# Layer 0's first wave taken by two pairs of batches behind attention, and its routing ahead of the second wave's scaling

## The chip, the cores and the metric

The kernel runs on one core of a Trainium2 chip. The metric is the device time of one execution in microseconds (us), lower is better; it is shown as the median of several runs. Engines are named TensorE (PE, with its weight load PEld), VectorE (DVE), ScalarE (ACT), GpSimd (POOL) and SyncE (SP). Each works through its own queue in order; semaphores carry what one waits for from another.

## The reference

Eight batches `b` of 128 tokens of width 128 go through two layers with attention over a context of 77 rows. The change lies in layer 0:

```
a   = attention(bit_linear(layernorm(x)), bit_linear(ctx))     # 16 query heads on 8 key heads
a   = layernorm(a) * gamma + beta                               # "mid"
x   = x + tanh(g0) * bit_linear(a, wo)                          # rms norm, rounding to 8 bits, product
t   = layernorm(x);  cw = top2(softmax(t @ router))             # 2 of 8 experts for each token
x   = x + tanh(g1) * sum_e cw[e] * (silu(t @ w1[e]) @ w2[e])
```

`bit_linear` divides a row by its root mean square, scales by 127 over its largest magnitude, rounds, and multiplies by weights rounded to -1, 0, 1. Layer 1 has plain attention and a dense block whose weights are mixed for each batch.

## The kernel before

The whole program is written out by hand: for each engine one sequence of calls, so the order of the source is the order of that engine's queue. The batches form two waves (`WB` = 4 batches each).

**Attention in layer 0** runs over 16 steps (a batch's two halves of the heads) and three more for the tail (`LOOP` = 19, `i` = 0 to 18). In a step TensorE does `scores(i)`, a turn of the maxima in odd steps, `scores_for_max(i + 3)`, the turn of the outputs of batch (i - 3)/2 in odd steps, `values(i - 1)`, and then what `beside` gives. VectorE shifts the queries, takes the maxima, divides the outputs and calls its own `beside`; ScalarE takes the exponentials and copies out of PSUM.

**What follows attention** ("post"), for wave 0: `post_batch(b)` on VectorE in steps 3, 5, 7, 9 gives each batch's mean and variance; with the fourth, GpSimd takes the reciprocal root (`inverse_root(("mid0", 0))`); `post_scaled(0)` in step 10 (`POST_STEP + 1`) scales four batches; ScalarE sums squares (`squares_post(0)`, step 11); GpSimd takes the next root; `post_scales(0)` in step 12 works out scales; `post_quantised(0)` in step 13 rounds in two passes over four batches; TensorE turns them (`turn_post0(0)`, step 14), ScalarE copies them, TensorE multiplies by `wo` in step 15 (`post0_half`); VectorE adds to `x` and takes statistics of each pair (`experts_half`, step 15), normalises (`experts_norm_half`, steps 16, 17); TensorE turns the pairs (`turn_experts_half`, steps 17, 18). An idle product stands in step 18.

**Experts.** Then TensorE multiplies by the router (`route(0)`) and goes through all eight experts for wave 0 and the first two for wave 1: `expert_out(n)` and `hidden(n + 2)` alternate. ScalarE's silu stands between `hidden(n)` and `expert_out(n)`. Wave 1 passes "post" beside this: `post_scaled(1)` on VectorE ahead of `route(0)`, ScalarE's `squares_post(1)` directly ahead of the first two silus, `turn_post0(1)` in the middle of `expert_out(1)`, `turn_experts(1)` behind `expert_out(2)`, `route(1)` in `expert_out(3)`, and in `expert_out(4)` `count_slots`, the products from which VectorE works out (`place_slots`) to which row of DRAM each token of wave 1 goes for its two chosen experts.

**GpSimd's queue** has behind that: eight indirect DMAs that scatter the rows (`slots_in`), then `inverse_root(("q1", 0))`, the root for layer 1's first queries. VectorE's `queries_norm(0)` needs it, and TensorE's `turn_queries(1, 0)` needs that, directly behind the last expert. Then come layer 1's first scores, the expert tiles of wave 1 (`tile_turn`, ...), attention of layer 1 and the dense block.

PSUM is held in rings: `t` and `o` with two buffers, `a` and `s` with one. A buffer is opened again only when its reader is done. The lines that say where ScalarE stands behind attention are

```
attention(0, beside_layer0)
act.wait_ge(sem("scaled_bq"), 1)
act.activation(spare[:, :], tg[:, 0:2], ACT.Silu)
squares_post(1)
hidden(0)
hidden(1)
```

Of the kernel before, what the change touches and what calls it, by code (L numbers as in the profile page):

```python
# [10 lines left out]
ALU = mybir.AluOpType  # L11
# [63 lines left out]
NORMS = ["ctx0", ("q0", 0), ("q0", 1), ("mid0", 0), ("rms0", 0), ("moe0", 0), ("moe0", 1), ("mid0", 1), ("rms0", 1), ("moe", 1),  # L75
# [12 lines left out]
POST_STEP = 2 * (WB - 1) + TURN_O  # L88

# [8 lines left out]
def build(nc, io):  # L98
    ctx = ExitStack()
    with ctx:  # L100
# [185 lines left out]

        def flat(v):
            return v.rearrange("t b d -> t (b d)")
# [9 lines left out]
        def _(pe):  # L298
# [144 lines left out]
            def attention(layer, beside):  # L443
                for i in range(LOOP):
# [23 lines left out]
            def turn_post0(w):  # L468
                pe.wait_ge(sem("lin_post0"), w + 1)
                turn_wave(("post0T", w), lin[:, w, :, :])  # L470

            def post0(w):
                wait_read(pe, ("post0T", w))
                product(("post0", w), "t",
                        lambda p: [(p[:, k * TOK:(k + 1) * TOK], linT[:, tokens(b)], w0q[:, Z_O:Z_ALL])
                                   for k, b in enumerate(batches(w))])

            def post0_half(half):
                wait_read(pe, ("post0T", 0))
                product(("post0_half", half), "t",  # L480
                        lambda p: [(p[:, k * TOK:(k + 1) * TOK], linT[:, tokens(2 * half + k)], w0q[:, Z_O:Z_ALL])
                                   for k in range(2)])
# [135 lines left out]
            def beside_layer0(i):  # L618
# [25 lines left out]
            def beside_expert(n):  # L644
                if n == 1:
                    turn_post0(1)
                if n == 3:
                    route(1)
                if n == 4:
                    count_slots()  # L650

            for n in range(EXPERTS):
                expert_out(n, beside_expert)
                if n == 1:
                    post0(1)
                if n + AHEAD < EXPERTS:
                    hidden(n + AHEAD)
                if n == 2:
# [1120 lines left out]
```

## Time and profile before

| what | value |
|---|---|
| median of 3 runs | 231.96 us (231.88 to 232.4) |
| the profiled execution's own time | 232.75 us |
| its span, first to last instruction | 230.9 us |
| TensorE busy | 212.4 us, 92% of the span |
| VectorE busy | 137.6 us, 60% |
| ScalarE busy | 111.4 us, 48% |
| GpSimd busy | 47.3 us, 20% |

The span is what the trace shows; the profiled execution's time lies 1.85 us above it and 0.79 us above the median of the runs. Times of instructions count from the start of the span. Busy time does not count instructions that only wait or issue a DMA. Layer 0's attention ends at about 78 us, its experts at 118.57 us, layer 1 fills the rest.

### The profile page before, as it was taken

The page shows a single profiled execution, that of the slowest core. Times are in us where ns is not written, and L with a number is a line of the kernel's source. Part 1 is how long each engine was busy: PE and PEld are TensorE (multiplying, and loading weights), DVE is VectorE, ACT ScalarE, POOL GpSimd, SP SyncE. Part 2 cuts the span into 40 slices and gives each one's busy share as a digit, 9 for nine tenths or more (in the row PEclk, how much of TensorE's full clock was granted, in tenths as well). Part 3 has the DMA queues.
Part 4 walks back from the last instruction along what each step waited for, and adds up shares of the span by engine and source line. Part 5 has one row for each costly group of instructions (what it writes and reads, how often), then busy time and mean ns, then how long its engine had stood idle before and what let it go on. Part 6 is the DMA issues. An engine that isn't in the chain of part 4 may idle for free.

```text
span 230.9 us, 5020 instructions
## 1 busy us (share of the span) xinstructions
PE 212.4 (92%) x1835; PEld 162.3 (70%) x1835; DVE 137.6 (60%) x457; ACT 111.4 (48%) x257; POOL 47.3 (20%) x76
## 2 busy tenths in 40 slices
PE   0797999999998899999999999989999998999895
PEld 0673667576677668777685996656656776899894
DVE  5688766566887788577565233647735355555311
ACT  4588385453544643247724664444344545003362
POOL 1702000023303231017640004731300112040000
PEclk9999999999999999999999999999999999999999
DMA  6999940000000232003875321100000000020011
GB/s 196 290 362 424 380 138 3 0 3 0 3 0 4 18 24 16 0 1 119 276 220 172 106 69 46 49 26 0 0 4 3 0 0 3 1 91 3 13 37 45
DMA packets 25791, 18.16 MB, mean 79 GB/s; under 512 B 11566, under 2 KB 22942, under 8 KB 25511
## 3 DMA queue, kind: packets, MB, share of 16 engines
q1 hardware_dynamic: 25255, 16.79, 24.1%
q0 software_dynamic: 512, 1.05, 1.4%
q8 instruction: 15, 0.25, 0.4%
q14 instruction: 9, 0.07, 0.1%
HBM read 14.24 MB, written 3.28 MB: 76 GB/s over the span
## 4 chain that ended last, share of the span: by engine, by line
PE 81%; DVE 9%; ACT 3%; DMA 3%; issue 2%; SPq 1%; POOL 0%; ACTq 0%; DVEq 0%
PE ps_s L310 19%; PE ps_a L310 17%; PE ps_o L427 10%; PE ps_t L303 8%; PE ps_t L310 8%; PE ps_o L534 7%; PE ps_o L310 4%; PE ps_t L747 3%; DMA const<-in_const 3%; PE ps_o L571 2%; DVE mx L1288 2%; PE ps_s L316 2%; DVE st L1209 1%; DVE lin L1274 1%; ACT q L938 1%
## 5 line engine op out<-in xcount | busy, mean ns | idle before, releaser
L1025 ACT ACTIVATE p<-ps_s 103x768 f32<-103x768 f32 x32 | 25.9, 811 | 33.0 <-PE ps_s L310 33.0
L1288 DVE TENSOR_REDUCE mx<-ps_a 128x8 f32<-128x616 f32 x30 | 23.9, 797 | 17.8 <-PE ps_a L310 17.5
L427 PE MATMUL ps_o<-p,vm 103*36 103x128 f32 x384 | 27.1, 277 | 0.0
L427 PEld LDWEIGHTS ps_o<-p,vm 103*36 103x36 f32 x384 | 18.9, 112 | 8.6 <-issue 7.4
L534 PEld LDWEIGHTS ps_o<-moe,p 128*128 128x128 f32 x160 | 19.4, 192 | 3.8 <-issue 3.3
L534 PE MATMUL ps_o<-moe,p 128*128 128x128 f32 x160 | 20.0, 276 | 0.0
L1188 ACT ACTIVATE q<-ps_o,mb 128x128 f32<-128x128 f32 x32 | 9.1, 368 | 21.5 <-PE ps_o L310 14.9
L854 POOL TENSOR_SCALAR nin<-mv 128x2 f32<-128x2 f32 (+2 forms) x15 | 3.2, 214 | 66.6 <-DVE mv L1212 59.9
L855 POOL TENSOR_TENSOR rstd<-nin,neghalf 128x4 f32<-128x4 f32 (+3 forms) x18 | 15.9, 881 | 1.5
L938 ACT ACTIVATE linT<-ps_t 128x128 f32<-128x128 f32 (+2 forms) x26 | 9.8, 379 | 12.5 <-PE ps_t L303 12.5
L310 PE MATMUL ps_s<-q,kblk 64*103 64x128 f32 x192 | 14.4, 282 | 0.5 <-ACT p L1025 0.5
L310 PE MATMUL ps_s<-q,mw 64*103 64x128 f32 x192 | 14.5, 283 | 0.0
L310 PEld LDWEIGHTS ps_s<-q,kblk 64*103 64x103 f32 x192 | 11.3, 165 | 3.5 <-issue 3.0
L1435 DVE SCALAR_TENSOR_TENSOR x<-ps_o,cw,x 128x128 f32<-128x128 f32 x40 | 11.2, 343 | 3.8 <-PE ps_o L534 3.6
L310 PEld LDWEIGHTS ps_s<-q,mw 64*103 64x103 f32 x192 | 11.1, 165 | 2.3 <-issue 1.8
L918 POOL DMA_INDIRECT mid<-slots_out,slot_u x8 | 7.9, 984 | 23.3 <-DMA slots_out<-y 21.3
L310 PE MATMUL ps_a<-mw,q 64*128 64x308 f32 x60 | 11.2, 449 | 1.5 <-DVE mx L1288 1.4
L1297 DVE TENSOR_TENSOR q<-ps_t,q 128x256 f32<-128x256 f32 x16 | 6.8, 424 | 9.4 <-PE ps_t L303 9.2
L310 PE MATMUL ps_a<-kblk,q 64*128 64x308 f32 x60 | 11.3, 453 | 0.9 <-DVE mx L1288 0.6
L1033 ACT ACTIVATE oT<-ps_o 128x256 f32<-128x256 f32 x16 | 6.1, 384 | 10.0 <-PE ps_o L427 10.0
L310 PE MATMUL ps_a<-linT,moe 128*128 128x512 f32 x20 | 9.5, 597 | 0.0
L747 PE MATMUL ps_t<-mw,q 128*128 128x128 f32 x64 | 8.5, 278 | 1.0 <-DVE mw L1690 0.7
(218 smaller groups left out, 422.2 us busy)
## 6 DMA issues: line engine op xcount, KB each, us to landing
tw<-in_tw SPq DMA_DIRECT2D x2, 2048.0 KB, 12.3
mw<-in_moe SPq DMA_DIRECT2D x13, 256.0 KB, 3.2
moe<-in_moe SPq DMA_DIRECT2D x2, 1024.0 KB, 9.3
slots_in<-mw SPq DMA_DIRECT2D x1, 832.0 KB, 16.5
x<-in_x SPq DMA_DIRECT2D x1, 512.0 KB, 6.0
base<-in_base SPq DMA_DIRECT2D x2, 256.0 KB, 5.4
slots_out<-mw SPq DMA_DIRECT2D x1, 512.0 KB, 18.0
slots_out<-p SPq DMA_DIRECT2D x8, 64.0 KB, 2.1
```

The source lines that it names most:

```text
L303: ins = pe.transpose(dst, src, ident[0:n, 0:n])
L310: ins = pe.matmul(out, lhsT, rhs, start=True, stop=True)
L427: ins = pe.matmul(o[64 * r:64 * r + VW, a * TOK:(a + 1) * TOK], vm[layer][:, b, c, a, r, :], p32[0:CH, n % PRING, r, c * TOK:(c + 1) * TOK ...
L534: ins = pe.matmul(p[:, k * D:(k + 1) * D], hT[:, n % 2, c, k * TOK:(k + 1) * TOK], moe2[:, n % E0, c, :], start=(c == 0), stop=(c == CK0 - 1))
L747: ins = pe.matmul(p[:, 0:D], uT[:, b % 2, c, :], mw[:, 1, b, c * D:(c + 1) * D], start=(c == 0), stop=(c == CK1 - 1))
L855: pool.tensor_tensor(rstd[0:p, i, 0:n], nin[0:p, i, 0:n], neghalf[0:p, 0:n], ALU.pow).then_inc(sem("rstd"), 1)
L918: pool.indirect_dma_start(mid[:, pick, k, :], None, slots_out, bass.IndirectOffsetOnAxis(slot_u[:, pick * WB + k:pick * WB + k + 1], 0)).t ...
L938: act.activation(dst, src, ACT.Identity, bias=bias, scale=scale).then_inc(bank_free(key), 1)
L1025: act.activation(p32[0:CH, n % PRING, :, :], bank(key)[0:CH, :, 0:NC * TOK], ACT.Exp).then_inc(bank_free(key), 1)
L1188: ins = act.activation(uT[:, b % 2, c, :], bank(("u", b))[:, c * TOK:(c + 1) * TOK], ACT.Gelu_apprx_tanh, bias=mb1[:, c, b:b + 1])
L1288: dve.tensor_reduce(mx[:, b % 3, a, :].rearrange("t (r c) -> t r c", r=SIDES)[:, :, 32:32 + HG], bank(key)[:, :, 0:KEYS].rearrange("t r (h ...
L1435: ins = dve.scalar_tensor_tensor(out=x[:, b, :], in0=bank(("y", n))[:, k * D:(k + 1) * D], scalar=cw[:, w, k, e:e + 1], in1=x[:, b, :], op ...
```

## The change

Wave 0 no longer passes "post" as four batches. A table `POSTS` names three groups, batches 0 and 1, 2 and 3, and 4 to 7, and all "post" functions take a group. The first group is scaled in step 6, squared in 7, rounded in 8 and turned in 12; the second is scaled in 10, squared in 11, rounded in 12 and turned in 13. The products by `wo` come in steps 13 and 14, the statistics with them, the normalising in 14 and 15, the turns for the experts in 16 and 17 (each ahead of `values_by_key`); the idle product is gone. GpSimd has one more root of each kind, the first two ahead of clearing `vm1`.

Behind attention, VectorE does `route(0)` ahead of `post_scaled` of wave 1 (now group 2); its scales and rounding come behind `add_expert(0)`. The rest of wave 1's way comes one expert later: `turn_post0(2)` in `expert_out(2)`, `turn_experts(1)` behind `expert_out(3)`, `route(1)` in `expert_out(4)`, `count_slots` in `expert_out(5)`. ScalarE's `squares_post(2)` stays ahead of the two silus.

```diff
 
 Z_Q, Z_K, Z_V, Z_O, Z_ALL = 0, 256, 384, 448, 576
 
-NORMS = ["ctx0", ("q0", 0), ("q0", 1), ("mid0", 0), ("rms0", 0), ("moe0", 0), ("moe0", 1), ("mid0", 1), ("rms0", 1), ("moe", 1),
+NORMS = ["ctx0", ("q0", 0), ("q0", 1), ("mid0", 0), ("rms0", 0), ("mid0", 1), ("rms0", 1), ("moe0", 0), ("moe0", 1),
+         ("mid0", 2), ("rms0", 2), ("moe", 1),
          ("q1", 0), ("q1h", 0), ("q1h", 1), *(("ffn1", m) for m in range(len(GROUPS)))]
 NORM_FORM = {"ctx0": (1.0 / D, 1e-6), "q0": (1.0 + 1e-6, 1e-11), "mid0": (1.0, 1e-5), "rms0": (1.0 / D, 1e-6),
...
+POSTS = [(0, 2), (2, 2), (4, 4)]
+SCALED_AT, SQUARES_AT, QUANT_AT, POST_TURN = [6, 10], [7, 11], [8, 12], [12, 13]
 
 Q1_BACK, Q1_MAKE = [3, 6], [5, 9]
...
                         scores_for_max(layer, i + AHEAD_A)
-                    if layer == 0 and i == POST_STEP + 6:
-                        pe.wait_ge(sem("w0q"), 3)
-                        for half in range(2):
-                            post0_half(half)
...
 
-            def turn_post0(w):
-                pe.wait_ge(sem("lin_post0"), w + 1)
...
+            def turn_post0(u):
+                pe.wait_ge(sem("lin_post0"), u + 1)
+                first, n = POSTS[u]
+                turn(("post0T", u), "t",
+                     lambda p: [(p[:, k * TOK:(k + 1) * TOK], lin_of(first + k), 128) for k in range(n)])
+
+            def post0(u):
+                pe.wait_ge(sem("w0q"), 3)
+                wait_read(pe, ("post0T", u))
...
                     keys0(K0_LATE.index(i), 1)
-                if i == POST_STEP + 5:
-                    turn_post0(0)
+                if i in POST_TURN and i > POST_TURN[0]:
+                    post0(POST_TURN.index(i) - 1)
+                if i in POST_TURN:
+                    turn_post0(POST_TURN.index(i))
+                if i == POST_TURN[1] + 1:
+                    post0(1)
                 if i == POST_STEP + 7:
+                    turn_experts_half(0)
                     values_by_key(0)
                 if i == POST_STEP + 8:
-                    turn_experts_half(0)
+                    turn_experts_half(1)
                     values_by_key(1)
-                if i == POST_STEP + 9:
-                    turn_experts_half(1)
-                    idle_products(1)
 
             attention(0, beside_layer0)
...
             for n in range(AHEAD):
                 hidden(n)
             def beside_expert(n):
-                if n == 1:
-                    turn_post0(1)
-                if n == 3:
+                if n == 2:
+                    turn_post0(2)
+                if n == 4:
                     route(1)
-                if n == 4:
+                if n == 5:
                     count_slots()
 
             for n in range(EXPERTS):
                 expert_out(n, beside_expert)
-                if n == 1:
-                    post0(1)
+                if n == 2:
+                    post0(2)
                 if n + AHEAD < EXPERTS:
                     hidden(n + AHEAD)
-                if n == 2:
+                if n == 3:
                     turn_experts(1)
             turn_queries(1, 0)
...
                                          sem("sums_column"), 1)
 
             inverse_root(("q0", 1))
+            inverse_root(("mid0", 0))
+            inverse_root(("rms0", 0))
 
             pool.wait_ge(sem("pv_done"), 7)
             for c in range(NC):
                 pool.memset(vm1[:, :, c, :, 0:HG * HD], 0.0).then_inc(sem("v1_cleared"), 1)
-            inverse_root(("mid0", 0))
-            inverse_root(("rms0", 0))
+            inverse_root(("mid0", 1))
+            inverse_root(("rms0", 1))
             for half in range(2):
                 inverse_root(("moe0", half))
-            inverse_root(("mid0", 1))
-            inverse_root(("rms0", 1))
+            inverse_root(("mid0", 2))
             routed(0)
+            inverse_root(("rms0", 2))
             inverse_root(("moe", 1))
             routed(1)
...
 
-            def squares_post(w):
-                act.wait_ge(sem("centred"), w + 1)
-                squares(lambda k: mid[:, w, k, :], lambda k: lin[:, w, k, :], ("rms0", w), WB, 128)
+            def squares_post(u):
...
                     queries(0, 1)
-                if i == POST_STEP + 2:
-                    squares_post(0)
-                if i == POST_STEP + 5:
-                    turned("post0T", 0)
+                if i in SQUARES_AT:
+                    squares_post(SQUARES_AT.index(i))
+                if i in POST_TURN:
+                    turned_post0(POST_TURN.index(i))
                 if i == POST_STEP + 6:
                     act.activation(bias_q[:, :], bias1[:, 0:HALVES], ACT.Copy, scale=HD ** -0.5).then_inc(
                         sem("scaled_bq"), 1)
                 if i == POST_STEP + 7:
+                    turned_half(0)
                     values_by_key(0)
                 if i == POST_STEP + 8:
...
 
             attention(0, beside_layer0)
             act.wait_ge(sem("scaled_bq"), 1)
             act.activation(spare[:, :], tg[:, 0:2], ACT.Silu)
-            squares_post(1)
+            squares_post(2)
             hidden(0)
             hidden(1)
             for n in range(EXPERTS):
                 hidden(n + AHEAD)
-                if n == 0:
-                    turned("post0T", 1)
-                if n == 2:
+                if n == 1:
+                    turned_post0(2)
+                if n == 3:
                     turned("moeT", 1)
                 if n in MASKS_AT:
...
                         maxima(layer, i + AHEAD_A)
-                    if layer == 0 and i == POST_STEP + 4:
-                        post_quantised(0)
-                    if layer == 0 and i == POST_STEP + 6:
-                        for half in range(2):
-                            experts_half(half)
...
 
             def post_batch(b):
-                w, k = b // WB, b % WB
-                i = norm_no[("mid0", w)]
+                u = min(b // 2, 2)
+                first, n = POSTS[u]
...
 
-            def post_scaled(w):
-                i = norm_no[("mid0", w)]
+            def post_scaled(u):
+                first, n = POSTS[u]
+                i = norm_no[("mid0", u)]
                 dve.wait_ge(sem("rstd"), i + 1)
-                for k in range(WB):
-                    ins = dve.scalar_tensor_tensor(out=mid[:, w, k, :], in0=mid[:, w, k, :],
+                for k in range(n):
+                    ins = dve.scalar_tensor_tensor(out=mid_of(first + k), in0=mid_of(first + k),
                                                    scalar=rstd[:, i, k:k + 1], in1=beta, op0=ALU.mult, op1=ALU.add)
                 ins.then_inc(sem("centred"), 1)
-                dve.wait_ge(sem("centred"), w + 1)
...
-            def post_scales(w):
-                quant_scales(("rms0", w), 128, WB)
-
-            def post_quantised(w):
-                quantise(lin_tile(w), lambda k: mid[:, w, k, :], ("rms0", w), "lin_post0")
+                dve.wait_ge(sem("centred"), u + 1)
+                i = norm_no[("rms0", u)]
+                link(dve.tensor_reduce(amax[:, i, 0:n], mid[:, first // WB, first % WB:first % WB + n, :], AX.X, ALU.max,
...
             dve.wait_ge(sem("tanh_gates"), 1)
 
             def beside_layer0(i):
-                if i == POST_STEP + 3:
-                    post_scales(0)
+                if i == SCALED_AT[1]:
+                    post_scaled(1)
+                if i == QUANT_AT[1]:
+                    post_scales(1)
                 if i % 2 == 0 and i // 2 + 1 < B:
                     mask_values(i // 2 + 1)
+                if i == QUANT_AT[0]:
+                    post_scales(0)
+                if i in QUANT_AT:
+                    post_quantised(QUANT_AT.index(i))
                 if i == 0:
                     dequantise(lambda k: yq[:, k, :], "ctx0", batches(1), NK, "yq", 3)
...
+                if i == POST_TURN[1] + 1:
+                    experts_half(1)
                     experts_norm_half(0)
-                if i == POST_STEP + 8:
+                if i == POST_TURN[1] + 2:
                     experts_norm_half(1)
                 if i >= TURN_O and (i - TURN_O) % 2 == 0:
                     post_batch((i - TURN_O) // 2)
-                if i == POST_STEP + 1:
+                if i == SCALED_AT[0]:
                     post_scaled(0)
 
             attention(0, beside_layer0)
             dve.wait_ge(sem("loaded_sorter"), 16)
             dve.tensor_copy(place_of[:, :, :, 0:DENSE], sorter[:, T_ASIDE:T_ALL].rearrange(
                 "t (n b e) -> t n b e", n=2, b=WB))
...
-            post_scaled(1)
             route(0)
-            post_scales(1)
-            post_quantised(1)
+            post_scaled(2)
             route_weights(0)
             for n in range(EXPERTS):
+                if n == 1:
+                    post_scales(2)
+                    post_quantised(2)
                 if n == E0:
                     queries_norm(0)
                 add_expert(n)
-                if n == 0:
+                if n == 1:
                     experts_statistics(1)
-                if n == 1:
+                if n == 2:
                     experts_norm(1)
-                if n == 2:
+                if n == 3:
                     route(1)
                     dve.tensor_tensor(seen[:, 0:WB, :], oh1, oh2, ALU.add).then_inc(sem("seen"), 1)
-                if n == 3:
+                if n == 4:
                     place_slots()
                     route_weights(1)
                 if n == E0 - 1:
```

The rows below give each engine's order as built: source line, operation, what is written and read, shape and count. Lines of the changed kernel are numbered anew.

TensorE at the end of layer 0's attention, before: the products by `wo` of both pairs (`ps_t<-w0q,linT`), turns of outputs (`oT`), values, the products `ps_t<-w,y1T` of `values_by_key`, turns of the normalised pairs (`lin`), an idle product on ones, the router.

```order
L310 MATMUL ps_t<-w0q,linT 128x128 x4
L303 MATMUL ps_t<-const,oT 128x128 x2
L427 MATMUL ps_o<-p,vm 36x128 x12
L310 MATMUL ps_t<-w,y1T 77x128 x4
L303 MATMUL ps_t<-const,oT 128x128 x2
L303 MATMUL ps_t<-const,lin 128x128 x2
L310 MATMUL ps_o<-w,y1T 77x128 x4
L303 MATMUL ps_t<-const,lin 128x128 x2
L316 MATMUL ps_s<-ones 128x128
L310 MATMUL ps_t<-router,linT 128x8 x4
```

The same place after:

```order
L318 MATMUL ps_t<-w0q,linT 128x128 x2
L318 MATMUL ps_s<-q,mw 103x128 x6
L311 MATMUL ps_t<-const,oT 128x128 x2
L435 MATMUL ps_o<-p,vm 36x128 x12
L311 MATMUL ps_t<-const,lin 128x128 x2
L318 MATMUL ps_t<-w,y1T 77x128 x4
L311 MATMUL ps_t<-const,oT 128x128 x2
L311 MATMUL ps_t<-const,lin 128x128 x2
L318 MATMUL ps_o<-w,y1T 77x128 x4
L318 MATMUL ps_t<-router,linT 128x8 x4
```

The products by `wo` of the second pair stand one step of scores earlier, each turn of a pair stands ahead of one product of `values_by_key` more, and the idle product is gone.

VectorE behind layer 0's attention, before: the copy of `place_of`, the scaling of wave 1 with its maximum (`amax`), and then the routing of wave 0 from the copy of the logits on:

```order
L1619 COPY place_of<-sorter 128x8x2
L1360 SCALAR_TENSOR_TENSOR mid<-mid,rstd,rows 128x128 x4
L1365 TENSOR_REDUCE amax<-mid 128x4
L1400 COPY logit<-ps_t 128x32
L1406 TENSOR_REDUCE mm<-logit 128x4
L1407 TENSOR_TENSOR code<-logit,mm 128x32
L1408 TENSOR_TENSOR code<-code,const 128x32
L1409 TENSOR_REDUCE mm<-code 128x4
```

The same place after, from the copy of `place_of` on:

```order
L1638 COPY place_of<-sorter 128x8x2
L1410 COPY logit<-ps_t 128x32
L1416 TENSOR_REDUCE mm<-logit 128x4
L1417 TENSOR_TENSOR code<-logit,mm 128x32
L1418 TENSOR_TENSOR code<-code,const 128x32
```

Further on, the last two rows of the routing and what follows them:

```order
L1420 TENSOR_TENSOR oh<-code,mm 128x32
L1424 TENSOR_TENSOR gap<-mm 128x4
L1368 SCALAR_TENSOR_TENSOR mid<-mid,rstd,rows 128x128 x4
L1373 TENSOR_REDUCE amax<-mid 128x4
L1429 TENSOR_SCALAR mm<-ediff 128x4
L1430 RECIPROCAL mm<-mm 128x4
L1431 TENSOR_SCALAR mm<-mm,tg 128x4
```

The thirteen rows of the routing now stand ahead of the scaling (`mid<-mid,rstd,rows`), and the weights of the experts (`mm<-ediff`) directly behind its maximum.

TensorE among the experts, before, from the `expert_out` two places ahead of the turn of wave 1's normalised rows to the first row of the counting (`seen,sorter`):

```order
L534 MATMUL ps_o<-moe,p 128x128 x8
L310 MATMUL ps_a<-linT,moe 128x512 x2
L303 MATMUL ps_t<-const,lin 128x128 x4
L534 MATMUL ps_o<-moe,p 128x128 x4
L310 MATMUL ps_t<-router,linT 128x8 x4
L534 MATMUL ps_o<-moe,p 128x128 x4
L310 MATMUL ps_s<-linT,moe 128x512 x2
L534 MATMUL ps_o<-moe,p 128x128 x4
L547 MATMUL ps_t<-seen,sorter 128x40
```

The same place after:

```order
L536 MATMUL ps_o<-moe,p 128x128 x8
L318 MATMUL ps_s<-linT,moe 128x512 x2
L311 MATMUL ps_t<-const,lin 128x128 x4
L536 MATMUL ps_o<-moe,p 128x128 x4
L318 MATMUL ps_t<-router,linT 128x8 x4
L536 MATMUL ps_o<-moe,p 128x128 x4
L318 MATMUL ps_a<-linT,moe 128x512 x2
L536 MATMUL ps_o<-moe,p 128x128 x4
L549 MATMUL ps_t<-seen,sorter 128x40
```

The rows keep their order among each other, but one more `expert_out` and `hidden` have gone by (the buffers `ps_a` and `ps_s` of `hidden` are swapped). GpSimd's rows behind it are as before: eight scatters, then the root for layer 1's queries.

## Rows read from the trace of the kernel before

**Rows 1.** The page: busy time by engine, and the granted clock in 40 slices

```profile
PE 212.4 (92%) x1835; PEld 162.3 (70%) x1835; DVE 137.6 (60%) x457; ACT 111.4 (48%) x257; POOL 47.3 (20%) x76
...
PEclk9999999999999999999999999999999999999999
```

**Rows 2.** TensorE's timeline, start, length, line, shape, count, idle before; attention's end in layer 0

```profile
71.51 0.41 PE L303 MATMUL ps_t<-const,oT 128*128 128x128 f32 x2 [0.29 <-DVE x L1384]
...
74.25 0.41 PE L303 MATMUL ps_t<-const,oT 128*128 128x128 f32 x2
75.74 0.44 PE L303 MATMUL ps_t<-const,lin 128*128 128x128 f32 x2 [1.07 <-DVE lin L1274]
...
77.14 0.39 PE L316 MATMUL ps_s<-ones 128*128 128x128 f32 x2
77.98 1.03 PE L310 MATMUL ps_t<-router,linT 128*128 128x8 f32 x8 [0.45 <-ACT linT L938]
```

**Rows 3.** The chain that ended last: start, length, what

```profile
70.13 0.66 PE ps_t L310 x4
...
82.54 1.78 PE ps_o L534 x16
84.33 1.72 PE ps_a L310 x4
...
100.91 0.87 PE ps_t L549 x8
...
118.57 0.62 PE ps_t L303 x4
```

**Rows 4.** VectorE's timeline, two places: inside attention, and around the two routings

```profile
54.24 0.42 DVE L1297 TENSOR_TENSOR q<-ps_t,q 128x256 f32<-128x256 f32 x1 [0.84 <-PE ps_t L303]
...
78.80 1.14 DVE L1360 SCALAR_TENSOR_TENSOR mid<-mid,rstd,rows 128x128 f32<-128x128 f32 x4 [0.97 <-POOL rstd L855]
...
80.69 0.19 DVE L1400 COPY logit<-ps_t 128x32 f32<-128x32 f32 x1
...
83.47 0.15 DVE L1223 TENSOR_TENSOR am<-amax,rstd 128x4 f32<-128x4 f32 x1
...
84.50 0.87 DVE L1245 TENSOR_SCALAR lin<-mid,comb 128x128 f32<-128x128 f32 x4
...
97.27 0.19 DVE L1400 COPY logit<-ps_t 128x32 f32<-128x32 f32 x1 [2.23 <-PE ps_t L310]
```

**Rows 5.** TensorE's timeline, scores inside attention and the second router's product

```profile
56.00 0.91 PE L310 MATMUL ps_s<-q,mw 64*103 64x128 f32 x12
...
96.10 1.06 PE L310 MATMUL ps_t<-router,linT 128*128 128x8 f32 x8 [0.33 <-ACT linT L938]
```

**Rows 6.** ScalarE's timeline, behind layer 0's attention

```profile
74.43 0.59 ACT L938 ACTIVATE vm<-ps_t 77x512 f32<-77x512 f32 x1 [0.64 <-PE ps_t L310]
...
79.97 0.31 ACT L1003 ACTIVATE lin<-mid 128x128 f32<-128x128 f32 x1 [0.25 <-DVE mid L1360]
...
81.15 1.00 ACT L1044 ACTIVATE p<-ps_a 128x1024 f32<-128x1024 f32 x1
```

**Rows 7.** GpSimd's timeline, the scatters and the norm behind them

```profile
104.39 1.23 POOL L904 DMA_INDIRECT slots_in<-lin,slot_u  x1 [3.19 <-DVE slot_u L1464]
...
113.52 0.96 POOL L904 DMA_INDIRECT slots_in<-lin,slot_u  x1 [0.30 <-issue]
115.93 0.19 POOL L854 TENSOR_SCALAR nin<-mv 128x4 f32<-128x4 f32 x1 [1.45 <-DVE mv L1212]
```

**Rows 8.** VectorE's timeline, the norm of layer 1's queries

```profile
117.36 1.11 DVE L1274 TENSOR_SCALAR lin<-x,mv,rstd 128x128 f32<-128x128 f32 x4 [1.52 <-POOL rstd L855]
```

**Rows 9.** TensorE's timeline, products on ones near the start

```profile
9.12 1.57 PE L316 MATMUL ps_s<-ones 128*128 128x128 f32 x6
...
14.41 1.05 PE L316 MATMUL ps_o<-ones 128*128 128x128 f32 x8
```

**Rows 10.** Whom TensorE waited for: total us, times, longest

```profile
PE ps_t L303 <- DMA const<-in_const: 1.1, 1, 1.1
```

More of the change, by code:

```diff
@@ L285, in lin_of, with mid_of @@
             return lin[:, b // WB, b % WB, :]
+        def mid_of(b):
+            return mid[:, b // WB, b % WB, :]
         def flat(v):
@@ L466, in attention @@
                     beside(i)
-            def turn_post0(w):
-                pe.wait_ge(sem("lin_post0"), w + 1)
[L470 to L482, printed above, removed]
+            def turn_post0(u):
[7 more added lines that the diff above has]
+                first, n = POSTS[u]
+                product(("post0", u), "t",
+                        lambda p: [(p[:, k * TOK:(k + 1) * TOK], linT[:, tokens(first + k)], w0q[:, Z_O:Z_ALL])
+                                   for k in range(n)])
             def turn_experts_half(half):
@@ L844, in inverse_root @@
                 n, p = (8, NK) if kind == "ctx0" else (GROUPS[key[1]][1] if kind == "ffn1" else
-                                                        2 if kind in ("moe0", "q1h") else WB, 128)
+                                                        2 if kind in ("moe0", "q1h") else
+                        POSTS[key[1]][1] if kind in ("mid0", "rms0") else WB, 128)
                 if kind in ("ctx0", "rms0"):
@@ L1044, in hidden, with turned_post0 @@
                 act.activation(hT[:, n % 2, :, :], bank(("h", n))[:, :, :], ACT.Silu).then_inc(bank_free(("h", n)), 1)
-            def squares_post(w):
-                act.wait_ge(sem("centred"), w + 1)
-                squares(lambda k: mid[:, w, k, :], lambda k: lin[:, w, k, :], ("rms0", w), WB, 128)
+            def squares_post(u):
+                act.wait_ge(sem("centred"), u + 1)
+                first, n = POSTS[u]
+                squares(lambda k: mid_of(first + k), lambda k: lin_of(first + k), ("rms0", u), n, 128)
+            def turned_post0(u):
+                first, n = POSTS[u]
+                move(("post0T", u), linT[:, first * TOK:(first + n) * TOK], bank(("post0T", u))[:, 0:n * TOK])
             def turned_group(key, m, bias=0.0):
@@ L1239, in dequantise, with quantise @@
                 ins.then_inc(sem(done), 1)
-            def quantise(dst, src, key, done):
+            def quantise(dst, src, key, done, n):
                 i = norm_no[key]
-                for k in range(WB):
+                for k in range(n):
                     ins = dve.tensor_scalar(dst(k), src(k), comb[:, i, k:k + 1], MAGIC, ALU.mult, ALU.add)
                 link(ins)
-                for k in range(WB):
+                for k in range(n):
                     ins = dve.tensor_scalar(dst(k), dst(k), -MAGIC, inv[:, i, k:k + 1], ALU.add, ALU.mult)
@@ L1342, in post_batch @@
             def post_batch(b):
-                w, k = b // WB, b % WB
-                i = norm_no[("mid0", w)]
+                u = min(b // 2, 2)
+                first, n = POSTS[u]
+                i, k = norm_no[("mid0", u)], b - first
                 link(dve.bn_stats(st[:, i, k, :], attn[:, b, :]))
                 ins = dve.bn_aggr(mv[:, i, k, :], st[:, i, k, :])
-                if k == WB - 1:
+                if k == n - 1:
                     ins.then_inc(sem("variance"), 1)
@@ L1376, in experts_statistics @@
             def experts_statistics(w):
-                residual(("post0", w), w * WB, WB, 0)
+                residual(("post0", 2), w * WB, WB, 0)
                 statistics(("moe", w), x_tile(w))
             def experts_half(half):
-                key = ("post0_half", half)
+                key = ("post0", half)
                 wait_full(dve, key)
```

18 lines of the change are left out of this document (11 added, 7 removed).

## The prediction

> **What bounds the kernel now.** I read the page first, for which engine has least room: TensorE is busy 92% of the span, VectorE 60%, ScalarE 48%, GpSimd 20% [rows 1]. Then I read TensorE's timeline around the change, because only a stretch in which TensorE stands still can be won there, and a stretch in which it has to stand still anew is lost at full price. The reader is to see that the attention steps of layer 0 lie back to back (a row of them has no idle time before it [rows 5]), and that the waits begin at their end: before the turn of 71.51, before that of 75.74 (1.07 us, for the normalised rows of the first pair) and before the router's product at 77.98 [rows 2]. Behind that the chain lies on TensorE again: `hidden` and `expert_out` alternate at 1.72 and 1.78 us, and 118.57 is the turn of layer 1's queries, the last thing that the change can move [rows 3]. Last I read the other queues at the two places where they set TensorE's waits: VectorE and ScalarE behind attention [rows 4, 6], GpSimd and then VectorE behind the routing of wave 1 [rows 7, 8].
>
> **Term 1: the end of attention gets shorter.** Before, from the end of the four `post0` products (70.13 + 0.66 = 70.79 [rows 3]) to the router's product (77.98) are 7.19 us. Work in it: 71.51 to 74.66 (the row of 74.25 ends there) is 3.15, and 75.74 to 77.53 is 1.79 [rows 2], so 2.25 is waiting. The idle product that is taken out is two rows at 0.13 (1.05 over eight [rows 9]), some 0.2 of it not overlapped. After the change the second half of the first wave is multiplied in step 14 in place of 15 and its statistics stand in VectorE's queue before `outputs(6)`, so both normalised pairs are ready before TensorE comes to turn them: the waits are gone.
>
> Two things are given back. The t ring has two buffers, and `turn_experts_half(1)` now opens the one in which `values_by_key(0)` put its product just one turn before; ScalarE needs some 0.1 to start and 0.59 to copy it [rows 6], TensorE has a turn of 0.41 [rows 2] in between: 0.3. And a turn of four tiles becomes two turns of two: 0.1 by the same rows. Gain: 2.25 + 0.2 - 0.3 - 0.1 = 2.05. Bounds: 2.45 with no such wait, 1.4 if an attention step is also held up.
>
> That could only be in step 9, where VectorE's queue grows most: five operations on the scales (83.47 to 84.50, 1.03) and two passes over two tiles (half of twice 0.87) now stand ahead of the shift of 54.24, which had 0.84 of idle time before it [rows 4]. It comes 1.03 + 0.87 - 0.84 = 1.06 later, ends at 55.72, and TensorE's scores of 56.00 [rows 5] need it: covered by 0.28. Without the cover at most 0.5 would be lost.
>
> **Term 2: the first experts wait for ScalarE.** ScalarE's queue is in order, and `squares_post` of wave 1 stands ahead of `hidden(0)`. It needs the scaled rows, which VectorE now makes behind all of `route(0)`. So the first silu hangs on a chain that starts with the router's product. Counted from that product's start:
> - to VectorE's copy of the logits: 97.27 - 96.10 = 1.17 [rows 4, 5] (the second routing, where nothing else held VectorE);
> - the routing: 80.69 to 83.47, 2.78 [rows 4];
> - the scaling of four batches until ScalarE starts: 78.80 to 79.97, 1.17 [rows 4, 6];
> - four squares: 79.97 to 81.15, 1.18; the silu 1.00 [rows 6]; 0.06 for TensorE to see it.
>
> Sum 7.36. TensorE gets to `expert_out(0)` in 82.54 - 77.98 = 4.56 [rows 2, 3], so it stands for 2.80. Before, squares and scaling ran while TensorE multiplied, and the silu of 81.15 was done 0.4 ahead. Behind the waiting squares in ScalarE's queue stand both silus and nothing else. VectorE's scales and quantising move behind `add_expert(0)`. That ends at 7.36 + 1.78 for `expert_out(0)`, 1.14 for the four additions (taken from the four scalings of 78.80), 1.03 for the scales and 1.74 for the passes: 13.05 from the router's product. TensorE turns these rows in the middle of `expert_out(2)`, at 7.36 + 1.78 + 1.72 + 1.78 + 1.72 + 0.89 = 15.25 [rows 3, 4], so this move is covered by 2.2; without the cover each microsecond would cost one. Bounds of term 2: 2.6 to 3.0, since each link is a row of before.
>
> **Term 3: the scatters are late for layer 1's queries.** `count_slots` moves from `expert_out(4)` to `expert_out(5)`: one pair `expert_out` and `hidden` later, 1.78 + 1.72 = 3.50 [rows 3]. Behind it hangs GpSimd's queue: eight scatters, and only then the reciprocal root that layer 1's first queries need. From the end of the counting (100.91 + 0.87 = 101.78 [rows 3]) to the end of the last scatter (113.52 + 0.96 = 114.48 [rows 7]) are 12.70. GpSimd then waited 1.45 for the statistics, so before this chain cost nothing. From its first operation at 115.93 [rows 7] to the end of VectorE's norm (117.36 + 1.11 = 118.47 [rows 8]) are 2.54, and 118.57 is TensorE's turn [rows 3].
>
> Now the operation can follow the scatter at once, 0.05 to 0.3 behind it: 12.70 + 0.1 + 2.54 + 0.06 = 15.4 from the counting to the turn. TensorE has 118.57 - 101.78 - 3.50 = 13.29 of work in that time. It stands for 2.1 (bounds 1.9 to 2.4), whatever the earlier terms did, because both counts start from the counting. The rows that the scatters wrote come back to SBUF 3.5 later against the expert work, and I count nothing for it: the products and scores of layer 1's first queries stand ahead of the first tile's turn on TensorE, and both move back by the 2.1. If that cover were too short, the wait would stand before that turn.
>
> **Sum.** -2.05 + 2.80 + 2.10 = +2.85. The profiled execution has a span of 230.9 and took 232.75, so it becomes 233.75 and 235.6. The median of the runs is 231.96, 0.79 under the profiled one; with the same difference 231.96 + 2.85 = **234.8 us**. From the terms' bounds: 2.6 + 1.9 - 2.45 = 2.05 and 3.0 + 2.4 - 1.4 = 4.0, so 234.0 to 236.0.
>
> **The rivals.**
> *Only the first wait.* If something in GpSimd's chain is shorter than in its rows, term 3 is hidden: 231.96 - 2.05 + 2.80 = 232.7. For it speaks only that GpSimd's spans are rough. Against it: the eight scatters start 1.30 apart (104.39 to 113.52 over seven [rows 7]), and they would have to take 2 us less in all.
>
> *The clock falls.* TensorE stands for 2.8 us, while its longest stop inside the work was some 1.1 so far. The granted clock reads full in every slice, even at the start [rows 1], but there six rows on ones took 1.57, 0.26 each, and later eight took 1.05, 0.13 each [rows 9]: half pace, 1.2 instead of 2.4 GHz, from 9.12 to 14.41 at least. Half of those 5.3 us is 2.7 lost, so the time would be 234.8 + 2.7 = 237.5. Against it: after the waits of 1.07 and 0.45 [rows 2] the products kept their pace. The Trainium skill (TensorE: Matmul & The Clock Gate, Part 1) has the array fall to 1.2 GHz after an idle stretch and rise to 2.4 GHz after a busy one; by that rule this case would follow if 2.8 us counts as such a stretch, which no row here tells.
>
> *The waits are given back.* The other side: TensorE's later waits take up terms 2 and 3. That would need waits for something that keeps its own time. If all 4.9 were taken up, the time is 231.96 - 2.05 = 229.9; from 2.85 on it is no longer slower. Against it: of all of TensorE's waits one is for a transfer, that of 1.1 for the constants at the start [rows 10]; the rest is for engines that themselves wait for TensorE, and they move along.
>
> **How the numbers follow.** Chances: my forecast 0.68, only the first wait 0.12, the clock 0.08, given back 0.12. A measurement of this kernel can tell about 0.2% from no change, 0.46 us. The forecast's range and the first rival together hold 0.80, so the range goes from 232.5 to 236.0. Faster comes from most of the last rival (0.07), the same from partial give-back (0.05), slower from the rest (0.88).
>
> **What would show it.** In the profile after: the router's product of wave 0 starts at about 75.9; no wait of 1 us before the turns of the first wave's normalised rows, one of 0.3 behind `values_by_key(0)`; TensorE idle some 2.8 before the first `expert_out`, released by ScalarE's silu, with ScalarE waiting for VectorE's scaling; the counting at about 105; GpSimd's root directly behind its eighth scatter, without the wait of 1.45; TensorE idle 2.1 before the turn of layer 1's queries, for VectorE's norm. Layer 1 should look the same, shifted. I am wrong if either of the two idle stretches is missing, if TensorE's products slow down behind them, or if attention's steps 9 to 13 take longer than before.

## The result and the profile after

The changed kernel takes 237.0 us in the median (six runs, 235.94 to 239.29) against 232.07 before (six runs, 231.88 to 232.48). The ratio is 1.022, with a 95% interval of 1.0167 to 1.0274, which leaves open whether it is more than 2%. That is slower, as forecast, but by 4.9 us where 2.85 were forecast, and above the range (232.5 to 236.0). The profiled execution took 237.72 us with a span of 235.9.

From the page of the changed kernel, busy time by engine and the granted clock in 40 slices, as [rows 1] show them of before:

```profile
PE 214.6 (91%) x1833; PEld 163.1 (69%) x1833; DVE 138.5 (59%) x463; ACT 111.6 (47%) x258; POOL 48.6 (21%) x80
...
PEclk9999999999999979999997999999999999999999
```

The clock is not full in two slices, the 15th and the 22nd. In the kernel before every slice was full. TensorE's timeline, changed kernel (start, length, line, shape, count, and in brackets the idle time ahead with what ended it):

```profile
48.96 0.91 PE L318 MATMUL ps_s<-q,mw 64*103 64x128 f32 x12
...
54.86 0.91 PE L318 MATMUL ps_s<-q,mw 64*103 64x128 f32 x12
...
72.94 0.38 PE L311 MATMUL ps_t<-const,oT 128*128 128x128 f32 x2
73.88 0.41 PE L311 MATMUL ps_t<-const,lin 128*128 128x128 f32 x2 [0.56 <-ACT vm L945]
...
75.00 0.99 PE L318 MATMUL ps_t<-router,linT 128*128 128x8 f32 x8
...
82.20 3.43 PE L536 MATMUL ps_o<-moe,p 128*128 128x128 f32 x16 [2.68 <-ACT p L1051]
...
87.45 1.95 PE L536 MATMUL ps_o<-moe,p 128*128 128x128 f32 x16
...
122.25 0.66 PE L311 MATMUL ps_t<-const,lin 128*128 128x128 f32 x4 [2.09 <-DVE lin L1285]
...
127.18 0.79 PE L318 MATMUL ps_a<-kblk,q 64*128 64x308 f32 x4
```

These answer to [rows 2, 3]. The wait of 1.07 ahead of the first pair's turn is gone, as is that of 0.45 ahead of the router's product (75.00); one of 0.56 for ScalarE's copy stands ahead of the second pair's turn. Then come two that were not there: 2.68 ahead of the first `expert_out` (82.20) and 2.09 ahead of the turn of layer 1's queries (122.25). And 82.20 shows 16 products in 3.43 us, where before took 1.95. The same places in the kernel before, which the rows ahead of the prediction don't have:

```profile
50.10 0.91 PE L310 MATMUL ps_s<-q,mw 64*103 64x128 f32 x12
...
70.06 1.16 PE L310 MATMUL ps_t<-w0q,linT 128*128 128x128 f32 x8
...
82.38 1.95 PE L534 MATMUL ps_o<-moe,p 128*128 128x128 f32 x16
...
85.88 1.05 PE L534 MATMUL ps_o<-moe,p 128*128 128x128 f32 x8
...
118.53 0.66 PE L303 MATMUL ps_t<-const,lin 128*128 128x128 f32 x4
...
121.79 0.79 PE L310 MATMUL ps_a<-kblk,q 64*128 64x308 f32 x4
```

A ledger by these starts and those of [rows 2] (the router's product at 77.98): the scores of step 8 of attention start at 48.96 for 50.10, 1.14 earlier; that is the start-up, which differs as much between profiles whatever the change (the same row starts at 49.28, 49.51 and 50.65 in those of three experiments below). From there to the router's product -1.84; to the first `expert_out` 7.20 for 4.40, +2.80; over it and the `hidden` behind it 5.25 for 3.50, +1.75; to the turn of the queries 34.80 for 32.65, +2.15; to layer 1's first scores 4.93 for 3.26, +1.67. To the end 108.72 for 109.11, -0.39. The sum is +5.0, the difference of the spans.

The causes stand in the other queues. ScalarE (the first square of wave 1, the first silu), then VectorE (the shift for step 10, the copy of the logits, the scaling, the norm of layer 1's queries), then GpSimd (first and last scatter, the operation ahead of the root):

```profile
79.96 0.31 ACT L1010 ACTIVATE lin<-mid 128x128 f32<-128x128 f32 x1 [2.66 <-DVE mid L1368]
...
81.15 1.00 ACT L1051 ACTIVATE p<-ps_a 128x1024 f32<-128x1024 f32 x1
```

```profile
54.19 0.41 DVE L1308 TENSOR_TENSOR q<-ps_t,q 128x256 f32<-128x256 f32 x1
...
76.02 0.19 DVE L1410 COPY logit<-ps_t 128x32 f32<-128x32 f32 x1 [0.87 <-PE ps_t L318]
...
78.80 1.13 DVE L1368 SCALAR_TENSOR_TENSOR mid<-mid,rstd,rows 128x128 f32<-128x128 f32 x4
...
121.08 1.11 DVE L1285 TENSOR_SCALAR lin<-x,mv,rstd 128x128 f32<-128x128 f32 x4 [3.66 <-POOL rstd L860]
```

```profile
109.48 1.23 POOL L911 DMA_INDIRECT slots_in<-lin,slot_u  x1 [3.19 <-DVE slot_u L1474]
...
118.62 0.96 POOL L911 DMA_INDIRECT slots_in<-lin,slot_u  x1 [0.30 <-issue]
119.65 0.19 POOL L859 TENSOR_SCALAR nin<-mv 128x4 f32<-128x4 f32 x1
```

ScalarE waited 2.66 us for the scaling, which starts at 78.80 behind the whole routing; its first square and its first silu fall on the same times as before [rows 6], although the router's product came 3 us sooner. On GpSimd the operation of 119.65 follows the last scatter (end 119.58) at once; the 1.45 of idle time of [rows 7] are used up. VectorE stood idle for 1.52 ahead of its norm, waiting for GpSimd, in [rows 8]; it is 3.66 now.

What the forecast did not have in its sum is in the windows (each row: stretch, busy time of PE, PEld, DVE, ACT, POOL, then the granted clock as a share of 2.4 GHz, share and rate of DMA):

```profile
82.00:84.00 2.00, 1.80 (x10) 1.80 (x11) 0.19 (x1) 1.06 (x2) 0.62 (x1) 0.66 0.38 23
84.00:86.00 2.00, 2.00 (x9) 1.76 (x9) 0.27 (x1) 0.00 (x0) 0.00 (x0) 0.50 0.38 23
86.00:88.00 2.00, 2.00 (x9) 1.12 (x8) 1.79 (x10) 0.29 (x1) 0.00 (x0) 0.99 0.44 26
122.00:124.00 2.00, 1.73 (x11) 1.55 (x12) 1.97 (x8) 0.60 (x1) 1.28 (x1) 0.89 0.41 125
124.00:126.00 2.00, 2.00 (x3) 0.77 (x3) 0.39 (x2) 0.30 (x1) 0.00 (x0) 0.50 1.09 317
126.00:128.00 2.00, 1.97 (x6) 0.30 (x4) 0.00 (x0) 1.08 (x2) 0.00 (x0) 0.75 0.98 287
```

Behind both waits the clock is granted at 0.50, the level of 1.2 GHz, and it is full again at the end of each group of windows (0.99) or on its way there (0.75). What the clock lacks of full in these windows adds up to 1.70 us in the first three (0.34, 0.50 and 0.01 of 2 us each) and 1.72 in the last three, which is what the ledger has there (+1.75 and +1.67).

### The profile page after: what moved, and what is told of

Its sections match the earlier page's. It is cut to its first block, busy times and chain, and to the rows that moved or that the text cites. A ratio compares the mean times of both kernels' runs of the same rounds, so it can differ in the third digit from the quotient of the medians.

```text
span 235.9 us, 5029 instructions
## 1 busy us (share of the span) xinstructions
PE 214.6 (91%) x1833; PEld 163.1 (69%) x1833; DVE 138.5 (59%) x463; ACT 111.6 (47%) x258; POOL 48.6 (21%) x80
## 4 chain that ended last, share of the span: by engine, by line
PE 72%; DVE 12%; POOL 4%; ACT 4%; issue 3%; DMA 2%; SPq 0%; ACTq 0%; DVEq 0%; POOLq 0%
PE ps_s L318 16%; PE ps_a L318 14%; PE ps_o L435 10%; PE ps_t L318 9%; PE ps_t L311 8%; PE ps_o L536 5%; PE ps_o L318 4%; POOL slots_in L911 3%; PE ps_t L751 3%; PE ps_o L573 2%; DMA x<-in_x 2%; DVE mx L1299 1%; DVE st L1220 1%; DVE lin L1285 1%; PE ps_s L324 1%
## 5 line engine op out<-in xcount | busy, mean ns | idle before, releaser
L536 PEld LDWEIGHTS ps_o<-moe,p 128*128 128x128 f32 x160 | 20.6, 203 | 6.9 <-ACT p L1051 3.5
L536 PE MATMUL ps_o<-moe,p 128*128 128x128 f32 x160 | 21.4, 289 | 2.7 <-ACT p L1051 2.7
L860 POOL TENSOR_TENSOR rstd<-nin,neghalf 128x2 f32<-128x2 f32 (+3 forms) x20 | 16.7, 837 | 1.7
L311 PE MATMUL ps_t<-const,lin 128*128 128x128 f32 x40 | 7.5, 286 | 4.1 <-DVE lin L1285 3.0
L1051 ACT ACTIVATE p<-ps_a 128x1024 f32<-128x1024 f32 x5 | 5.1, 1020 | 10.6 <-PE ps_a L318 10.6
```

The costliest lines, as they stand in the source:

```text
L311: ins = pe.transpose(dst, src, ident[0:n, 0:n])
L536: ins = pe.matmul(p[:, k * D:(k + 1) * D], hT[:, n % 2, c, k * TOK:(k + 1) * TOK], moe2[:, n % E0, c, :], start=(c == 0), stop=(c == CK0 - 1))
L860: pool.tensor_tensor(rstd[0:p, i, 0:n], nin[0:p, i, 0:n], neghalf[0:p, 0:n], ALU.pow).then_inc(sem("rstd"), 1)
```

## The experiments

Theory: the pairs save 1.84 us; the routing ahead of the scaling and the later counting each make TensorE stand still, for 2.8 and 2.15 us; and the clock falls behind each stop, for another 1.7. Rivals: the work by pairs is itself the cost; the waits only move elsewhere; the products behind the waits are slow for another reason. (Some expectations speak of 2.64 for the first wait; that is 7.20 less the 4.56 of the chain, the difference is where the product's start is read.) All are timed against the kernel before, whose median was 231.78 us beside the first four and 232.0 beside the others; its granted clock read 0.998 to 1.000 in each of those runs.

**ScalarE's squares behind the first silus.**

```diff
-            squares_post(2)
             hidden(0)
             hidden(1)
+            squares_post(2)
```

> The changed kernel with ScalarE's squares of the second wave moved behind its first two silus. Theory (two new waits, and TensorE's clock falls behind each): the wait of 2.64 us ahead of the first expert and the 1.74 us of slow products behind it are gone; the wait of some 2.1 us ahead of layer 1's query turn stays, with slow products of up to 1.7 behind it. So 4.4 below the changed kernel where that had both slow stretches: 232.3 to 234.2 us. Rival (the cost lies in the work by pairs itself, not in the waits): within 1 us of the changed kernel, 236 to 238.

Measured: 233.27 us (ten runs, 231.46 to 233.61), ratio 1.0044 (1.0019 to 1.0069). TensorE's timeline:

```profile
77.99 1.88 PE L318 MATMUL ps_s<-linT,moe 128*128 128x512 f32 x4
79.70 1.95 PE L536 MATMUL ps_o<-moe,p 128*128 128x128 f32 x16
...
118.00 0.66 PE L311 MATMUL ps_t<-const,lin 128*128 128x128 f32 x4 [2.08 <-DVE lin L1285]
```

Two windows of it, behind the first expert's start and behind the second wait:

```profile
82.00:84.00 2.00, 2.00 (x12) 1.28 (x11) 1.83 (x9) 0.62 (x2) 1.22 (x2) 1.00 0.46 28
...
120.00:122.00 2.00, 2.00 (x3) 0.67 (x2) 0.14 (x1) 0.55 (x1) 0.00 (x0) 0.50 1.06 316
```

The first wait is gone (79.70 follows without idle time) and with it the slow stretch there; the second, 2.08, and a clock of 0.50 behind it are left. The ten runs fall in two: two with a clock of 1.0 took 231.46 and 231.55, eight with 0.991 to 0.993 took 232.92 to 233.61. The theory holds, the rival of 236 to 238 is out.

**GpSimd's root ahead of the last two scatters.**

```diff
                 for k in range(WB):
+                    if pick and k == 2:
+                        inverse_root(("q1", 0))
                     pool.indirect_dma_start(
...
-            inverse_root(("q1", 0))
             add_bias(0)
```

> The changed kernel with GpSimd's reciprocal root for layer 1's first queries put ahead of the last two scatters in place of behind all eight. Theory: the wait ahead of layer 1's query turn (2.1) and the slow products behind it (1.7) go; the first wait and its slow stretch stay: 232.7 to 234.7 us. The tile rows come some 1.4 later, which may cost up to 1 at the first tile. Rival (the scatters are late for the tiles too, so that the wait only moves to the first tile turn): 235.5 to 237.5.

Measured: 233.63 us (four runs, 232.63 to 234.59), ratio 1.0093 (1.0057 to 1.0129). TensorE's timeline, and two windows, in the first wait and behind it:

```profile
82.42 2.05 PE L536 MATMUL ps_o<-moe,p 128*128 128x128 f32 x16 [2.67 <-ACT p L1052]
...
118.73 0.66 PE L311 MATMUL ps_t<-const,lin 128*128 128x128 f32 x4
```

```profile
80.00:82.00 2.00, 0.00 (x0) 0.00 (x0) 1.77 (x7) 1.81 (x9) 0.60 (x3) 1.00 0.47 28
...
84.00:86.00 2.00, 2.00 (x9) 1.08 (x8) 1.35 (x6) 0.00 (x0) 0.00 (x0) 1.00 0.37 22
```

The second wait is gone, and no other took its place. The first is there with 2.67, but in this execution the clock stayed full behind it and the 16 products took 2.05. The runs: 232.63 and 232.96 at a clock of 1.0, 234.31 and 234.59 at 0.993. So the same stop may or may not let the clock fall, from execution to execution (read by the mean clock of each run). Between these two pairs of runs a fall is worth 1.65, between the two groups of the ten runs above 1.8.

**Both.** The two edits together.

> Both edits: squares behind the first two silus, and the root ahead of the last two scatters. Theory: no new wait is left, the granted clock stays full, and what stays is the shorter end of attention, 1.84 us: 229.8 to 231.0 us, below the kernel before. Rival (the work by pairs costs, or a wait moves on to the tiles): 232 us or more.

Measured: 229.86 us (four runs, 229.68 to 230.37), ratio 0.9914 (0.9897 to 0.993): 1.9 below the kernel before, clock 1.0 in every run.

```profile
79.91 1.95 PE L536 MATMUL ps_o<-moe,p 128*128 128x128 f32 x16
...
116.12 0.66 PE L311 MATMUL ps_t<-const,lin 128*128 128x128 f32 x4
...
121.39 0.44 PE L311 MATMUL ps_t<-const,y 128*128 128x128 f32 x2 [0.38 <-DMA y<-slots_in]
```

Neither wait is left. Of the rival that a wait moves on to the tiles a small part is true: 0.38 ahead of the first tile's turn, released by the transfer of the rows that were scattered last. The kernel with the root alone moved has the same order of scatters and shows no wait there in its profile (its first tile's turn is at 123.57), so the 0.38 is not there each time.

**The pairs alone.** All that concerns the second wave is put back; the core of it on VectorE, with the turn, the counting and GpSimd's order one expert earlier to match:

```diff
-            route(0)
             post_scaled(2)
+            route(0)
+            post_scales(2)
+            post_quantised(2)
             route_weights(0)
```

> One part of the change alone: the first wave by two pairs, while all of the second wave's way is put back to where it was before (scaling ahead of the routing, turn in the second expert, counting in the fifth). Theory: 1.84 us at the end of attention, no new wait, full clock: 229.8 to 230.8 us. Rival (pairs cost VectorE and GpSimd more than they save): 231.5 us or more.

Measured: 230.33 us (four runs, 229.72 to 230.68), ratio 0.9929 (0.9906 to 0.9951), clock 1.0. The router's product, the first `expert_out` and the turn of the queries:

```profile
76.00 0.99 PE L318 MATMUL ps_t<-router,linT 128*128 128x8 f32 x8
...
80.53 2.05 PE L536 MATMUL ps_o<-moe,p 128*128 128x128 f32 x16
...
116.81 0.66 PE L311 MATMUL ps_t<-const,lin 128*128 128x128 f32 x4
```

From the router's product to the first `expert_out` are 4.53 (4.40 before), with no wait ahead of either. The pairs are a gain; they don't cost. The interval overlaps that of both edits (0.9897 to 0.993), so the routing ahead of the scaling and the later counting show no gain of their own even where their waits are taken out.

**The waits filled.** Products on ones, whose result nobody reads, at the start of both waits:

```diff
+            idle_products(11, bank(("moeT_half", 1))[:, 0:128])
             for n in range(EXPERTS):
                 expert_out(n, beside_expert)
...
+            idle_products(9)
             turn_queries(1, 0)
```

> The changed kernel with products on ones, whose results nobody reads, in both waits: eleven ahead of the first expert, nine ahead of layer 1's query turn (0.11 us a row, two rows each: 2.4 and 2.0 us). The waits themselves stay. Theory (the waits cost 2.64 + 2.1 and, beside that, the clock of an idle TensorE falls): granted clock 1.00 in every run, 233.9 to 235.0 us, runs within 1.2 us of each other. Rival (the products behind the waits are slow for another reason, such as VectorE or transfers beside them): 236 to 238 as the changed kernel.

Measured: 234.72 us (four runs, 234.59 to 235.59), ratio 1.0129 (1.0103 to 1.0155), clock 1.0 in every run.

```profile
79.58 2.62 PE L324 MATMUL ps_t<-ones 128*128 128x128 f32 x22
82.42 2.05 PE L536 MATMUL ps_o<-moe,p 128*128 128x128 f32 x16 [0.23 <-ACT p L1053]
...
118.57 2.17 PE L324 MATMUL ps_s<-ones 128*128 128x128 f32 x18
120.84 0.66 PE L311 MATMUL ps_t<-const,lin 128*128 128x128 f32 x4
```

The waits are as long (82.42 and 120.84 start when ScalarE and VectorE let them), but 0.23 of the first is idle and none of the second, and the 16 products take 2.05. This separates the two costs: 2.7 (234.72 for 232.0) is what the waits cost net of the pairs, and in the median 2.3 of the 237.0 were the clock. That the products should be slow for another reason falls.

**Half filled.** The same with five and four products in place of eleven and nine.

> The same with five and four such products, so that TensorE still stands idle for some 1.5 and 1.2 us. If it is the length of the stop that counts, these are about as short as the 1.1 us stops of the kernel before, which never showed a lower clock: 1.00 in every run, 233.9 to 235.0 us. Rival (any stop at these places lets the clock fall): clock 0.986 to 0.993, 235.5 to 238.

Measured: 234.89 us (five runs, 234.36 to 236.11), ratio 1.0116 (1.0097 to 1.0135), clock 0.998 to 1.0.

```profile
81.05 1.28 PE L324 MATMUL ps_t<-ones 128*128 128x128 f32 x10
83.89 2.05 PE L536 MATMUL ps_o<-moe,p 128*128 128x128 f32 x16 [1.56 <-ACT p L1053]
...
122.29 0.66 PE L311 MATMUL ps_t<-const,lin 128*128 128x128 f32 x4 [1.19 <-DVE lin L1287]
```

TensorE stood idle for 1.56 and 1.19 and the clock held in all five runs. Of the stops seen here those of 1.6 us or less never cost the clock, those of 2.1 to 2.7 did in most runs. (The run of 236.11, the profiled one, has no fall either: its scores of step 8 start at 50.65, late from the start-up.)

**The other part alone.** The kernel before with `route(0)` ahead of `post_scaled(1)` and the second wave one expert later, without pairs; the core on VectorE:

```diff
-            post_scaled(1)
             route(0)
-            post_scales(1)
-            post_quantised(1)
+            post_scaled(1)
             route_weights(0)
```

> The other part of the change alone: the first wave by four batches as before, but its routing ahead of the second wave's scaling and the second wave's way one expert later. Theory: both waits are there without the gain at the end of attention: 231.8 + 2.64 + 2.2 = 236.6 us where the clock stays full, 1.7 more for each fall: 236.4 to 240.2 us. Rival (the waits arise only because the pairs are early): 231.5 to 234 us.

Measured: 239.18 us (four runs, 237.02 to 239.62), ratio 1.0316 (1.0291 to 1.0341).

```profile
77.15 1.03 PE L310 MATMUL ps_t<-router,linT 128*128 128x8 f32 x8 [0.45 <-ACT linT L938]
...
84.39 2.05 PE L534 MATMUL ps_o<-moe,p 128*128 128x128 f32 x16 [2.68 <-ACT p L1044]
...
122.80 0.66 PE L303 MATMUL ps_t<-const,lin 128*128 128x128 f32 x4 [2.10 <-DVE lin L1274]
```

Both waits are there with the same lengths, 2.68 and 2.10, so they don't come from the pairs being early. By run: 237.02 at a clock of 1.0, 238.74 at 0.992, 239.61 and 239.62 at 0.985: by the mean clock none, one and two falls. The first adds 1.7, the second 0.9, in single runs. The profiled execution is that of 237.02: both stops are in it, and its clock stayed full behind both.

**The rings swapped.** A try to take out the new wait of 0.56, on top of both edits:

```diff
-                product(("v1", i), "to"[i],
+                product(("v1", i), "ot"[i],
```

> The third kernel (both edits) with the two PSUM rings of the products by key swapped, so that the turn of the second pair no longer opens the buffer that ScalarE is still copying. Theory: the wait of 0.56 us at that turn goes: 229.2 to 229.7 us. Rival (another wait takes its place, for VectorE's outputs of the last batch): 229.7 to 230.4, no change.

Measured: 229.73 us (four runs, 229.36 to 230.04), ratio 0.9903 (0.9883 to 0.9923), not to be told from the 229.86 without it.

```profile
73.26 0.38 PE L311 MATMUL ps_t<-const,lin 128*128 128x128 f32 x2
74.17 1.10 PE L318 MATMUL ps_t<-w,y1T 128*77 128x128 f32 x8 [0.53 <-DVE attn L1318]
```

The turn of 73.26 no longer waits, and the product behind it waits 0.53 for VectorE's outputs of the last batch instead. The rival was right: another wait took its place.

## Why the prediction was wrong

**Term 1** (-2.05): the shorter end of attention gave -1.84 by the ledger, and the pairs alone a kernel 1.45 below the one before. That it came so near is in part luck. The waits that went away add up to 1.81 by the idle times of [rows 2] (0.29, 1.07 and 0.45) and not to 2.25: the forecast took the end of the products by `wo` from the chain (70.79), where the timeline has 70.06 + 1.16 = 71.22. The wait given back to the ring was 0.56 and not 0.3. So 1.25 of the 1.84 is waiting; the other 0.59 is work, the idle product and starts that lie closer, where the forecast had a net 0.1.

**The cover in step 9**: it held, by as little as was forecast. VectorE's shift starts at 54.19, 1.09 later against the steps (54.24 less the 1.14 of the start-up is 53.10), and ends at 54.60; the scores that need it start at 54.86, 0.26 behind it and without idle time ahead. No row of attention from 48.96 to 72.94 has any. Steps 12 and 13 are longer than before (3.05 for 2.83 and 3.06 for 2.30 between the starts of their scores), by the turns and products that moved into them; that sign of being wrong came true by work, not by a wait.

**Term 2** (+2.80): +2.80 by the starts, 2.68 of it idle. The mechanism is right, the fit to the hundredth is luck: the first link, from the router's product to the copy of the logits, took 76.02 - 75.00 = 1.02 and not 1.17, and TensorE's own way is 4.40 by the timeline and not 4.56, so both counts were too long by about the same. ScalarE waits for VectorE, VectorE has just left the routing. Moving the squares alone takes it away.

**Term 3** (+2.10): +2.15, 2.09 of it idle, with GpSimd's root right behind the eighth scatter. Moving the root alone takes it away. Both also come without the pairs.

**The cover for the second wave's rows**: it held; no wait stands ahead of `turn_post0(2)`, at 91.84. So did that for the tiles, whose first turn is at 128.75 without a wait; the 0.38 came where the last two scatters were put behind the root.

**The sum**: the waits and the gain came to +3.11 by the ledger (-1.84 + 2.80 + 2.15) and to 2.7 in the runs whose clock was held by idle products (234.72 for 232.0), for +2.85 forecast. The step that failed is the one from there to the time, which put the clock at nothing: the rival "the clock falls" got 0.08 and was left out of the range, when it is what happens in most executions, and in some of them behind both waits. By the mean clock of each run it fell at least once in all six: three at a mean of 0.993 took 235.94 to 236.29, three at 0.986 took 237.72 to 239.29. I had argued against it that products kept their pace behind waits of 1.07 and 0.45. That row is true and does not bear on a stop of 2.7, as the half filled kernel shows from the other side: behind a stop of 1.56 the clock held in all five runs, behind those of 2.68 and 2.09 it fell in the profiled execution of the changed kernel. The price was mis-sized as well: 2.7 for one fall, read from products at half pace near the start of the program. The granted clock reads full there [rows 1], so no row shows that stretch to be such a fall; the two falls that the trace shows cost 1.75 and 1.67. With those the case would have come to 234.8 + 1.7 = 236.5 for one fall, somewhat above the three runs of that kind, and to 234.8 + 3.4 = 238.2 for two, inside the other three. That the rival's 237.5 lies near the median is luck.

The Trainium skill (TensorE: Matmul & The Clock Gate, Part 1) states that an array that idles goes down to 1.2 GHz and one that is kept busy runs at 2.4; the windows of 0.50 behind both waits agree, and so does the full clock where the waits were filled. The stop of 2.67 behind which it stayed at 1.00 shows that not each stop of this size does it; what decides it in an execution stays open here.

The rival "only the first wait" fell with the 2.09 us, "given back" with the ledger: behind layer 1's first scores 0.39 came back.

## What to carry to other kernels

When an operation moves in one queue, ask what stands behind it in the queue that reads it: here a scaling that went behind a routing held up, through four squares that stood first in ScalarE's order, the silus that TensorE needed at once. A step made one turn later takes its slack from the tightest chain behind it, and on GpSimd that was a root queued behind eight scatters; let the short operation with an urgent reader go ahead of the long ones. And price a new wait of TensorE with its clock: what was 2.7 us of waiting cost 4.4 in the profiled execution, and either idle products in the wait or no wait at all saved that 1.7.

## What the runs showed of the hardware

Whether a stop lowers the clock is not the same in each execution of one kernel: by the mean clock it fell in eight runs of ten of the kernel with a stop of 2.08 us, and in two of four of that with one of 2.67 (the stops are read from the profiled execution of each). The kernels with such stops therefore spread over 2 to 3.4 us, where the others spread over 0.6 to 1.3 (or 1.75 with one late start-up). A first fall costs 1.65 to 1.8 us whichever of the two stops it follows; a second one beside it added 0.9 (single runs without the pairs) to 1.9 (medians of three runs of the changed kernel). The lowest times are those of both edits, 229.86 us, with or without the swapped rings; the pairs alone, 230.33, are not clearly apart from them.
